# Attention with q and k stacks: the four loads of a group begun four steps apart

### What does this kernel compute?

```python
# x: (4, 1024, 512), c: (4, 512), 16 heads of 32
ada = silu(c) @ Wada.T + bada            # six shifts, scales and gates
h = modulate(rmsnorm(x, g1), scale_msa, shift_msa)
q, k, v = heads(h @ Wqkv.T + bqkv)
q = rmsnorm(q, gq) * 32 ** -0.5
k = rmsnorm(k, gk)
o = softmax(q @ k.T) @ v
x = x + gate_msa * (o @ Wproj.T + bproj)
h = modulate(rmsnorm(x, g2), scale_mlp, shift_mlp)
x = x + gate_mlp * (gelu(h @ Wfc1.T + bfc1) @ Wfc2.T + bfc2)
```

### What was edited?

With `first` the first step of the group before, the load of each unit is put at these steps (never earlier than one step after its store):

| unit | before | after | read from |
|---|---|---|---|
| k half 0 | first + 4 | first + 7 | first + 16 |
| q half 0 | first + 12 | first + 11 | first + 16 |
| k half 1 | first + 5 | first + 15 | first + 20 |
| q half 1 | first + 20 | first + 19 | first + 24 |

```diff
 for step, n in FIN_AT.items():
     b, g, kind, half = UNIT[n]
     first = STEPS * (NG * b + g - 1)
-    at = first + 4 + half if kind == "k" else first + NT * (half + 1) + 4
+    at = first + NT * (half + 1) + (-1 if kind == "k" else 3)
     STACK_LOAD.setdefault(max(step + 1, at), []).append(n)
```

### What did one profiled run look like?

The page is one execution under the profiler, slowest core; times in us unless marked ns, Lnnn a source line. Parts: engine busy times, 40 slices in busy tenths (PEclk is TensorE's granted clock), DMA queues, the critical chain, the costliest instruction groups (busy, mean ns, idle before and its releaser), DMA issues. The chain is left out here.

```text
span 1892.3 us, 23267 instructions
## 1 busy us (share of the span) xinstructions
PE 1767.5 (93%) x8368; PEld 1141.6 (60%) x8368; DVE 1101.9 (58%) x1343; ACT 920.6 (49%) x1110; POOL 364.7 (19%) x296
## 2 busy tenths in 40 slices
PE   4899989999999999999787599999999999999998
PEld 1554444555555545554222378888878787878787
DVE  4578867888988888878678554324241424232311
ACT  2277666777777777777576343222222222122221
POOL 1100100010110110000000442424142423333331
PEclk7999999999999999999899699999999999999999
DMA  5555454465554565454551522202020101001000
GB/s 186 155 135 145 129 123 123 118 153 161 141 124 125 138 159 131 121 128 114 118 117 53 167 89 62 62 17 61 17 61 17 50 28 50 22 22 56 6 29 23
DMA packets 137611, 176.69 MB, mean 93 GB/s; under 512 B 33668, under 2 KB 58244, under 8 KB 137528
## 3 DMA queue, kind: packets, MB, share of 16 engines
q1 hardware_dynamic: 122472, 158.79, 32.0%
q10 hardware_dynamic: 15056, 16.81, 2.8%
HBM read 124.63 MB, written 50.92 MB: 93 GB/s over the span
## 5 line engine op out<-in xcount | busy, mean ns | idle before, releaser
L616 ACT ACTIVATE probs<-scores,shift 128x1024 f32<-128x1024 f32 x512 | 549.3, 1114 | 218.5 <-PE scores L456 216.6
L681 DVE TENSOR_TENSOR sums<-sums,probs 128x2048 f32<-128x2048 f32 x192 | 444.9, 2317 | 42.6 <-ACT probs L616 38.4
L456 PE MATMUL scores<-q_stack,k_stack 128*128 128x512 f32 x1024 | 348.2, 426 | 16.6 <-DMA q_stack<-parts_scratch 10.2
L456 PEld LDWEIGHTS scores<-q_stack,k_stack 128*128 128x128 f32 x1024 | 171.6, 190 | 266.7 <-ACT probs L616 131.8
L1148 PE MATMUL acc<-w_hi,act_parts 128*128 128x512 f32 x1024 | 317.4, 391 | 0.0
L469 PE MATMUL pv<-probs,v 128*32 128x512 f32 x2048 | 276.8, 613 | 0.4 <-ACT probs L616 0.4
L1111 POOL TENSOR_TENSOR act_parts<-act_full,act_parts 128x512 fp32r<-128x512 f32 x128 | 169.9, 1328 | 498.7 <-ACT act_parts L1062 498.1
L1055 ACT ACTIVATE act_full<-up,f_bias 128x512 f32<-128x512 f32 x128 | 88.2, 689 | 336.4 <-PE up L1165 317.1
L1148 PEld LDWEIGHTS acc<-w_hi,act_parts 128*128 128x128 f32 x1024 | 190.7, 188 | 38.6
L1165 PE MATMUL up<-z_hi,w_hi 128*128 128x512 f32 x512 | 201.2, 393 | 5.1 <-POOL z_lo L1098 5.1
L1165 PE MATMUL up<-z_lo,w_hi 128*128 128x512 f32 x512 | 200.4, 391 | 0.0
(11 more groups left out here) (134 smaller groups left out, 2094.9 us busy)
## 6 DMA issues: line engine op xcount, KB each, us to landing
parts_scratch<-parts SPq DMA_DIRECT2D x64, 512.0 KB, 3.1
k_stack<-parts_scratch SPq DMA_DIRECT2D x128, 256.0 KB, 5.3
q_stack<-parts_scratch SPq DMA_DIRECT2D x128, 256.0 KB, 5.9
xt<-in_x SPq DMA_DIRECT2D x32, 256.0 KB, 3.0
heads_out<-o_out SPq DMA_DIRECT2D x32, 256.0 KB, 2.0
out<-result SPq DMA_DIRECT2D x32, 256.0 KB, 2.0
inverse<-inverse_scratch SPq DMA_DIRECT2D x124, 64.0 KB, 2.1
heads<-heads_out SPq DMA_DIRECT2D x30, 256.0 KB, 3.4
```

Source lines behind the costliest of these rows:

```text
L456: mm = nc.tensor.matmul(scores[p][:, i, :], k_stack[s][:, h, j * P:(j + 1) * P], q_stack[half][:, h, :], start=True, stop=True)
L616: nc.scalar.activation(probs[L % RING][:, 2 * p:2 * p + 2, :], scores[p][:], ACT.Exp, bias=small["shift"][:]).then_inc(exp_done, 1)
L681: nc.vector.tensor_tensor(sums[:], a[:], probs[l % RING][:], ALU.add).then_inc(added, 1)
```

### What were the times without the change?

| | |
|---|---|
| measured time, median of 3 | 1893.84 us |
| profiled execution, its own time | 1894.07 us |
| span of its profile | 1892.3 us |
| PE busy over the span | 1767.5 us (93%) |
| DVE busy | 1101.9 us (58%) |
| ACT busy | 920.6 us (49%) |
| scores on PE, first and last start | 93.4 and 1028.4 us |
| PE busy in 90 to 324 us | 216.63 of 234 us |
| PE busy in 324 to 558 us | 231.84 of 234 us |
| PE busy in 558 to 792 us | 232.38 of 234 us |
| PE busy in 792 to 1030 us | 215.91 of 238 us |
| k_stack loads, issue to landing, median | 5.3 us |
| q_stack loads, issue to landing, median | 5.9 us |

### Faster or slower?

Faster: a run takes 1.6% less time than it did.

The changed kernel takes 1863.62 us (median of four, 1860.82 to 1864.95) against 1894.51 us for the kernel before in the same comparison: 30.9 us less, ratio 0.9838 with a 95% interval of 0.9827 to 0.985. The forecast was 1878 us, 1871 to 1888. The direction was right and the gain nearly twice as large.

What follows compares the result with a forecast made beforehand. The prediction took TensorE to bound the attention stage while projections are mixed in, and late loads to show at once from step 208. Its sum was 1894 - 12 (late q load) - 4 (inverse chain) = 1878 us, range 1871 to 1888.

Steps and rivals of the forecast that it cites:

- The late q load: Eight steps from 895 us: group 13's q load, behind a projection's store, holds TensorE 10.7 us; 12 us gained.
- The inverse chain: Steps where two k loads and a q load bracket the chain take 25.30 us against 21.10; 4 us gained.
- Elsewhere I take nothing, as TensorE is full.: Attention stage with projections still mixed in: TensorE is busy 99% of 324 to 558 us, so no gain taken.
- The way to the other side: Second k half, lead five steps not fifteen: behind waiting stores, two about 10 us waits for k, 1898 us; slower 0.07.

### Why was the prediction wrong in size?

**The main cause.** The forecast gain was 16 us and the measured one 30.9 us. In the kernel before, up to three loads of 1 MB into the k and q stacks were issued right around the small store of the inverse of the row sums (two ahead of it, one between it and its spread back over the partitions, in the half of eight steps in which a group's k is loaded). The chain of small transfers came late, and VectorE stood 36.7 us of the attention stage waiting for it (9 waits); since it works in order, its next sums and its reading out of a finished projection came late too, and TensorE stood still for the row sums or for the next projection. Behind such a stall it ran at a lower granted clock for a while. After the change one q load stands ahead of the chain and one k load behind it, and the wait is 1.2 us. With no load moved at all, but VectorE freed of this wait (it multiplied by another tile, so the division by the row sums is left out), the kernel took 1873.19 us against 1894.97: 21.8 of the 30.9 us. The second cause, partly hidden by the first, is one q load held behind a store whose data came late, for which the scores stood about 10 us; with that load moved as well and still no wait for the inverse, both k loads at their old steps, 1861.88 us, no slower than the changed kernel's 1863.62.

**The late q load: right as a stall, too much was booked on it.** The prediction said that a q load queued behind a store whose data came late held TensorE for 10.7 us, and that one step earlier it would be out of the way, for 12 us. The load was indeed issued ahead of the store, and the eight steps from 209 went from 34.56 to 23.56 us, 11.0 gained. But with the q loads alone moved these steps gained only 4.3 us (30.25 us), and with the k loads alone moved 7.4 (27.18 us). With q moved, the late inverse, 7.9 us of wait on VectorE, stopped the row sums for 9.1 us. The two waits lay over each other, and both had to go.

**The inverse chain: mechanism right, size a little low.** The prediction took 4 us for the one later half in which the three loads surround the chain (from step 225), by comparing it with its neighbour of 21.10 us. It fell from 25.28 to 19.62 us, 5.7 gained, of which 4.9 us is idle time of TensorE. The neighbour was no clean measure: it follows the stall of the q load, and its mean granted clock was 0.95; without the wait for the inverse it took 19.15 us at 1.00.

**The step that failed: "Elsewhere I take nothing, as TensorE is full."** It was read from the middle of the stage, where TensorE is busy 231.84 of 234 us, and there it held nearly: the 160 steps from 49 gained 2.2 us, although five of the nine waits for the inverse, 11.9 of the 36.7 us, lie in them. The same table had 216.63 of 234 us for the first stretch, which the prediction passed over. In the eight steps from 33 on, TensorE was busy 35.44 of 42.00 us, the same three loads surrounded the same chain, and VectorE waited 5.97 us for the inverse: 7.2 us were gained there, 4.9 of them idle time of TensorE. The other 2.3 us, and all of the 2.3 us gained in the next eight steps, is the clock: idle time aside, the same products took less time at a mean granted clock of 1.00 than at 0.93, a cost behind the stall for which the prediction had no term. With these 9.5 us and the 2.2 us of the middle the forecast would have been 1866 us (1878 - 11.7).

**The way to the other side: did not happen.** It was feared that k half 1, with a lead of five steps in place of fifteen, would come late behind a held store. No wait for k or q is left in the changed kernel. With both k halves loaded together, half 1 eight steps sooner, the time was the same, 1863.86 us, so the short lead cost nothing and the even spacing gained nothing.

### What carries over to other kernels?

When bulk loads and a latency-bound chain of small transfers share one issuing queue, put the bulk load behind the chain's last link, not ahead of it or between its links; how evenly the bulk is spread mattered nothing here. Sum an idle time over the whole stage before pricing it (here 36.7 us for one line, of which 11.9 us, beside a full TensorE, was worth 2.2), and look separately at each stretch in which the main engine is below full, since 93% busy in one of four stretches held 9.5 us of gain. Compare a stretch with a neighbour only where both have the same granted clock. Where two waits end near each other, removing one can uncover the other: in the eight steps from 209 a stall of 9.8 us went with the q loads moved alone, and one of 9.1 us took its place.

### What did the runs show of the hardware?

A small transfer behind bulk transfers of the same queue took several times its own time. From the issue of the inverse's store (8 KB) to the issue of the spread, which waits for it to land, in the half from step 33: 2.2 us with no load near it (a store of 512 KB stood 0.8 us ahead), 5.7 with one load of 1 MB 2.4 us ahead, 8.3 with two ahead, 8.8 with two ahead and one behind. In other halves of the changed kernel it is 1.4 us with nothing issued in the 5 us ahead (from step 153), and 4.6 with the 512 KB store 0.4 us ahead (from step 209). Over all halves the store's median from issue to landing went from 4.0 us to 1.4. In the Trainium skill, page "DMA: Bandwidth & Descriptors", section "Queues, rings and completion order", each DMA engine takes the descriptors of one queue in the order of its ring; the trace agrees, as the loads ahead made it 8.3 us in place of 2.2 and the one behind added 0.5.

The same section says that a semaphore's increment lands only after all earlier writes of that DMA engine, across its queues; by that, giving the chain a queue of its own might not free it of loads in flight. No run here shows it.

The granted clock of TensorE rose with the gaps closed: in the half from step 33 a mean of 0.93 of 2.4 GHz before and 1.00 after, in the one from step 209 0.83 and 0.94, where before TensorE had stood idle for 9.8 us. Behind the 4.60 us stall of the half from step 33 it was 0.50, the 1.2 GHz level, for 5.1 us, and what TensorE did in them took 3.0 us at 1.00. Busy time of TensorE between the same row stores fell by 2.3, 2.3, 1.5, 0.5 and 0.8 us in the halves from steps 33, 41, 209, 217 and 225: together some 7 of the 29 us between the spans, an estimate of the clock's part.

The output store, which now follows a k load, lands later (median 4.7 us, 2.0 before), and nothing waits for it long enough to show.
